# Attention denominators widened on ScalarE, their transposes and the pair taps moved forward, in a two-layer graph kernel

**Profile.** How to read it: one execution, slowest core, us unless ns; L and a number is a source line. 1 busy time by engine, 2 the same in 40 slices (tenths; PEclk the granted TensorE clock), 3 DMA queues, 4 the chain that set the end, 5 groups by cost and what they waited for, 6 DMA issues and landing times. The chain is left out here.

```text
span 674.5 us, 14946 instructions
## 1 busy us (share of the span) xinstructions
PE 597.0 (89%) x4962; PEld 517.4 (77%) x4962; DVE 505.6 (75%) x966; ACT 474.7 (70%) x1534; POOL 471.3 (70%) x347
## 2 busy tenths in 40 slices
PE   3367698989899998989899898989899998999984
PEld 2257597978788797878788797979787887978783
DVE  2364578797988979787878979797879879785422
ACT  2156494959688695949598795959497796959431
POOL 6915376886869696876868696878868695964243
PEclk9568598999999999989999999999899999999998
DMA  5935181543627181634527191725337181800000
GB/s 172 232 108 97 32 188 33 157 94 110 130 84 165 31 201 39 176 68 122 112 94 156 31 218 31 180 54 159 78 102 145 57 177 32 193 28 2 17 18 16
DMA packets 51392, 69.79 MB, mean 103 GB/s; under 512 B 4523, under 2 KB 38852, under 8 KB 47140
## 3 DMA queue, kind: packets, MB, share of 16 engines
q1 hardware_dynamic: 51364, 69.44, 42.5%
HBM read 48.25 MB, written 20.97 MB: 103 GB/s over the span
## 5 line engine op out<-in xcount | busy, mean ns | idle before, releaser
L516 ACT ACTIVATE prob<-prob,minus_max 128x128 f32<-128x128 f32 x512 | 198.0, 396 | 15.3 <-DVE minus_max L760 15.3
L410 POOL TENSOR_TENSOR prob<-prob,neg 128x1024 f32<-128x1024 f32 x64 | 157.6, 2463 | 5.0
L406 POOL TENSOR_TENSOR prob<-adj_t,we 128x1024 f32<-128x1024 f32 x64 | 124.2, 1941 | 28.8 <-PE ps_t L1014 24.1
L516 ACT ACTIVATION_READ_ACCUMULATOR prob<-prob,minus_max 128x1 f32 x512 | 100.3, 196 | 0.0
L725 DVE TENSOR_TENSOR prob<-ps_s,prob 128x1024 f32<-128x1024 f32 x48 | 57.8, 1203 | 36.1 <-PE ps_s L955 36.1
L974 PE MATMUL ps<-h_hi,w_hi 128*128 128x256 f32 (+1 forms) x272 | 82.0, 301 | 2.3 <-POOL h_lo L420 2.3
L527 ACT ACTIVATE probT<-ps_t 128x512 f32<-128x512 f32 x128 | 69.1, 596 | 20.5 <-PE ps_t L1014 20.5
L760 DVE TENSOR_REDUCE minus_max<-prob 128x8 f32<-128x1024 f32 x64 | 77.7, 1214 | 1.2
L974 PE MATMUL ps<-h_hi,w_lo 128*128 128x256 f32 (+1 forms) x272 | 78.0, 287 | 0.0
L974 PE MATMUL ps<-h_lo,w_hi 128*128 128x256 f32 (+1 forms) x272 | 77.9, 287 | 0.0
L1014 PE MATMUL ps_t<-ident,prob 128*128 128x128 f32 x512 | 69.3, 279 | 2.3 <-ACT probT L527 2.3
(11 more groups left out here) (194 smaller groups left out, 1693.8 us busy)
## 6 DMA issues: line engine op xcount, KB each, us to landing
Q<-qk_dram SPq DMA_DIRECT2D x64, 256.0 KB, 4.8
qk_dram<-q_split SPq DMA_DIRECT2D x16, 512.0 KB, 2.8
qk_dram<-k_split SPq DMA_DIRECT2D x16, 512.0 KB, 3.4
K<-qk_dram SPq DMA_DIRECT2D x32, 256.0 KB, 7.0
K<-qk_dram SPq DMA_DIRECT2D x64, 128.0 KB, 7.6
xt<-in_x_dram SPq DMA_DIRECT2D x16, 256.0 KB, 4.3
adj_t<-in_adj_dram SPq DMA_DIRECT2D x16, 256.0 KB, 2.7
xr<-in_x_dram SPq DMA_DIRECT2D x16, 256.0 KB, 2.8
```

What stands on the lines that cost most here:

```text
L406: gp.tensor_tensor(prob[:, b], adj_t[:, parity, b].unsqueeze(1).broadcast_to([P, H, P]), we[:, :].unsqueeze(2).broadcast_to([P, H, P]), AL ...
L410: gp.tensor_tensor(prob[:, b], prob[:, b], neg[:, b].unsqueeze(1).broadcast_to([P, H, P]), ALU.add).then_inc(edge_made, 1)
L516: last = nc.scalar.activation(prob[:, b, h], prob[:, b, h], ACT.Exp, bias=minus_max[:, b, h:h + 1], accum_out=sums[:, b, h:h + 1])
```

**Timings so far.**

| | us |
|---|---|
| median of 3 runs | 676.44 (674.59 to 678.78) |
| the profiled execution, its own time | 676.26 |
| its span in the profile | 674.5 |
| PE busy | 597.0 (89%) |
| DVE busy | 505.6 (75%) |
| ACT busy | 474.7 (70%) |
| POOL busy | 471.3 (70%) |

**Task.**

```python
h = relu(layernorm(x))                                   # layer 0, 8 heads of 16
scores = q @ k.T / sqrt(16) + adj * W_e                  # per head, masked where adj == 0
x = x + (softmax(scores) @ v) @ W_o.T

h = relu(layernorm(x))                                   # layer 1
c = relu(bn(conv17(relu(bn(conv1(h))))) + h)             # 17 taps along the nodes
s = h @ w_se.T + b_se
nmp = (exp(-dist(s)) * adj) @ relu(h @ w_msg.T + b_msg)
gi, gh = [c, nmp] @ w_ih.T + b_ih, h @ w_hh.T + b_hh
r, z = sigmoid(gi_r + gh_r), sigmoid(gi_z + gh_z)
n = tanh(gi_n + r * gh_n)
x = x + (1 - z) * n + z * h
```

**Modification.** Five things move; no instruction is added or dropped.

1. The widening of the reciprocals goes from VectorE (a copy) to ScalarE (an activation with Copy), behind `n_hi` and ahead of the last `probT` copy. The last reciprocal goes between the last two instructions of `even_columns`.
2. On TensorE the four transposes of `rden_wide` come right behind the transposes of the last graph, ahead of pair taps 3 to 5 and the next group's first scores.
3. All pair taps come ahead of the output projection, and the gate pass on `n_hi`, `n_lo` of `gin` ahead of the passes that need `c_lo`.
4. On VectorE `y` comes ahead of `row_max` and `x2`, and `c_lo` ahead of the second layer norm's moments. On ScalarE `ghn` comes ahead of `c_hi`.
5. At the top of TensorE's step the transposes of the adjacency matrix come ahead of those of `xn2`.

```diff
@@ ScalarE @@
                     nc.scalar.activation(n_hi[:, :], ps_nmp, ACT.Copy).then_inc(n_hi_made, 1)
+                if has(t):
+                    groups(act, rden_made, t, G)
+                    groups(act, spread_full, t - 1)
+                    nc.scalar.activation(rden_wide[:, :, :],
+                                         rden[:, :, :].rearrange("p b h -> p (b h)").unsqueeze(2)
+                                         .broadcast_to([P, G * H, HD]), ACT.Copy).then_inc(rden_widened, 1)
                 copy_probT(3)
...
-                    groups(act, y_made, l)
-                    groups(act, gin_full, l - 1)
-                    nc.scalar.activation(c_hi[:, :], y[:, :], ACT.Relu).then_inc(c_hi_made, 1)
                     groups(act, ghn_full, l)
                     groups(act, rg_made, l - 1)
                     nc.scalar.activation(ghn[:, :], ps_ghn, ACT.Identity,
                                          bias=vec[:, V_HH + 2:V_HH + 3]).then_inc(ghn_made, 1)
+                    groups(act, y_made, l)
+                    groups(act, gin_full, l - 1)
+                    nc.scalar.activation(c_hi[:, :], y[:, :], ACT.Relu).then_inc(c_hi_made, 1)
@@ VectorE, even_columns @@
                     V_.scalar_tensor_tensor(odd_res[:, :, :], odd_sub[:, :, :], minus_scale[:, :],
                                             res_halves[:, :, :, 1], ALU.mult, ALU.add).then_inc(odd_res_made, 1)
+                    denominator(t, 3)
                     V_.scalar_tensor_tensor(y_halves[:, :, :, 0], y_halves[:, :, :, 0], scale12[:, 1:2],
                                             res_halves[:, :, :, 0], ALU.mult, ALU.add)
@@ VectorE, step @@
                 even_columns()
-                denominator(t, 3)
...
-                widen_denominators(t)
...
                     V_.tensor_tensor(aT[:, :], ps_av, aT[:, :], ALU.mult).then_inc(aT_made, 1)
+                if has(l):
+                    groups(dve, conv2_full, l)
+                    groups(dve, odd_res_made, l)
+                    V_.scalar_tensor_tensor(y_halves[:, :, :, 1], ps_pairs, scale12[:, 1:2], odd_res[:, :, :],
+                                            ALU.mult, ALU.add).then_inc(y_made, 1)
                 row_max(p, 0)
...
                     V_.tensor_tensor(x2[:, q].rearrange("p b n -> p (b n)"), ps_wo,
                                      xr[:, :, :].rearrange("p b n -> p (b n)"), ALU.add).then_inc(x2_made, 1)
                 if has(l):
-                    groups(dve, conv2_full, l)
-                    groups(dve, odd_res_made, l)
-                    V_.scalar_tensor_tensor(y_halves[:, :, :, 1], ps_pairs, scale12[:, 1:2], odd_res[:, :, :],
-                                            ALU.mult, ALU.add).then_inc(y_made, 1)
-                if has(t):
-                    groups(dve, x2_made, t)
-                    moments(x2[:, q], st2, mv2, stats2, moments2, t, 1)
-                if has(l):
                     groups(dve, c_hi_made, l)
                     groups(dve, gin_full, l - 1)
                     V_.scalar_tensor_tensor(c_lo[:, :], y[:, :], 0.0, c_hi[:, :].bitcast(F32),
                                             ALU.max, ALU.subtract).then_inc(c_lo_made, 1)
+                if has(t):
+                    groups(dve, x2_made, t)
+                    moments(x2[:, q], st2, mv2, stats2, moments2, t, 1)
@@ TensorE @@
                 if has(l):
-                    groups(pe, xn2_made, l)
-                    groups(pe, y_made, l - 1)
-                    transposes(ps_h2T, xn2).then_inc(h2T_full, 1)
                     if has(t):
                         count(pe, edge_added, t * G + 1)
                     groups(pe, probT_made, t - 1, 2 * G)
                     transposes(ps_adjT, adj_t[:, 1 - q]).then_inc(adjT_full, 1)
+                    groups(pe, xn2_made, l)
+                    groups(pe, y_made, l - 1)
+                    transposes(ps_h2T, xn2).then_inc(h2T_full, 1)
...
                 weigh(2)
                 flip(3)
-                pair_taps(3, 6)
...
-                scores(p, 0, 1 - q)
                 if has(t):
                     groups(pe, rden_widened, t)
                     groups(pe, out_made, t - 2)
...
                     last.then_inc(spread_full, 1)
+                pair_taps(3, 6)
...
+                scores(p, 0, 1 - q)
                 weigh(3)
-                pair_taps(6, 7)
+                pair_taps(6, EVEN_TAPS)
                 if has(t):
                     groups(pe, aT_made, t)
...
                     last.then_inc(wo_full, 1)
-                pair_taps(7, EVEN_TAPS)
...
                     three(ps_z, W_IZ1, n_parts, False, False)
+                    groups(pe, edge_added, t, G)
+                    groups(pe, cand_made, l - 1)
+                    three(ps_gin, W_IN1, n_parts, True, False)
                     groups(pe, c_lo_made, l)
                     three(ps_r, W_IR0, c_parts, False, True).then_inc(r_full, 1)
                     three(ps_z, W_IZ0, c_parts, False, True).then_inc(z_full, 1)
-                    groups(pe, edge_added, t, G)
-                    groups(pe, cand_made, l - 1)
-                    three(ps_gin, W_IN1, n_parts, True, False)
                     three(ps_gin, W_IN0, c_parts, False, True).then_inc(gin_full, 1)
```

More of the change, by code:

```diff
@@ L732, in even_columns @@
                 def even_columns():
[L735 to L749, removed]
+                    if has(l):
+                        groups(dve, even_full, l)
+                        groups(dve, odd_made, l)
+                        V_.tensor_tensor(odd_sub[:, :, :], ps_even, odd[:, :, 1:HALF + 1], ALU.add)
+                        groups(dve, c_lo_made, l - 1)
+                        groups(dve, c_hi_made, l - 1)
+                        V_.tensor_tensor(y_halves[:, :, :, 0], ps_even, odd[:, :, 0:HALF], ALU.add
+                                         ).then_inc(odd_added, 1)
+                        groups(dve, odd_added, l)
+                        groups(dve, res_made, l)
+                        V_.scalar_tensor_tensor(odd_res[:, :, :], odd_sub[:, :, :], minus_scale[:, :],
+                                                res_halves[:, :, :, 1], ALU.mult, ALU.add).then_inc(odd_res_made, 1)
+                    denominator(t, 3)
+                    if has(l):
+                        V_.scalar_tensor_tensor(y_halves[:, :, :, 0], y_halves[:, :, :, 0], scale12[:, 1:2],
+                                                res_halves[:, :, :, 0], ALU.mult, ALU.add)
                 def low_qk(n):
@@ L767, in denominator @@
                         V_.reciprocal(rden[:, b], sums[:, b]).then_inc(rden_made, 1)
[L769 to L776, removed]
                 if has(l):
@@ L1123, in step @@
                 flip(3)
-                pair_taps(3, 6)
-                if isinstance(t, int) and t == -1:
-                    setup(2, EARLY)
-                scores(p, 0, 1 - q)
                 if has(t):
@@ L1135, in step @@
                     last.then_inc(spread_full, 1)
+                pair_taps(3, 6)
+                if isinstance(t, int) and t == -1:
+                    setup(2, EARLY)
+                scores(p, 0, 1 - q)
                 weigh(3)
-                pair_taps(6, 7)
+                pair_taps(6, EVEN_TAPS)
                 if has(t):
```

**Forecast.** TensorE was taken to bound the kernel. An xn2 gain of perhaps 0.2 us plus 0.6 us slack brought its transposes about 0.75 us earlier a step; 15 x 0.75 = 11 us, so 676.4 - 11 = 665 us, range 655 to 673.

**After the run.**

| | before | after |
|---|---|---|
| median, us | 675.52 (673.05 to 678.78, 4 runs) | 650.12 (648.27 to 650.41, 4 runs) |
| the profiled execution's span, us | 674.5 | 648.6 |
| PE busy, us | 597.0 (89%) | 594.3 (92%) |
| DVE busy, us | 505.6 (75%) | 461.9 (71%) |
| ACT busy, us | 474.7 (70%) | 483.9 (75%) |

What follows compares the result with a forecast made beforehand.

Steps and rivals of the forecast that it cites:

- TensorE bounds the kernel: Where the change acts, TensorE is busy nearly without a break; its one large wait is before the output projection.
- its wait of 1.6 us a step in front of the output projection nearly goes: TensorE's wait for VectorE's aT product, 20.7 us in 13 steps, was to nearly vanish.
- the pair taps fill what the earlier product leaves: Pair taps moved ahead of the projection give TensorE work for most of the wait left by the earlier aT product.
- The widening costs ScalarE about 0.6 us in a hole: The copy leaves VectorE, 2.37 us, and fills part of ScalarE's 1.73 us of idleness with about 0.6 us.
- The way to a slower kernel: Widening takes 2.4 us on ScalarE, delaying probT copy and transposes: 1.3 us a step net, 685 us; slower by over 1%: 0.05.
- The aT product comes 1.0 us sooner: On VectorE, aT comes some 1.0 us earlier, not 2.4, as it then waits for the next group's first scores.
- c_lo ahead of the second norm's moments uses up that us: On VectorE, c_lo, 0.99 us, now precedes the moments, so they start about where they did.
- xn2 gains perhaps 0.2 us: The second norm's normalised output comes perhaps 0.2 us earlier, as GpSimd is free sooner for its rstd.
- 0.6 us of slack between xn2 and its transposes: Normalising ends at 342.25, transposes begin at 342.89; with this slack the transposes come about 0.75 us earlier a step.
- the GpSimd term: The perhaps 0.2 us that xn2 gains because GpSimd is free sooner for the second norm's rstd.
- The ceiling of 24 us: Most the change could win: TensorE's wait before the projection, 15 steps x 1.6 us; the whole was not expected.

**Why the prediction was wrong.**

The direction was right, the size was not: 665 us with a range from 655 to 673, against 650.12 measured; a gain of 25.4 us where 11 were forecast.

**The main cause of the outcome** is that VectorE's widening copy stood blocked by GpSimd. In the kernel before it takes 2.37 us in every steady step, from SBUF to SBUF, beside a GpSimd addition of 2.43 us, and ends just behind it; with GpSimd idle it takes 0.42 us. ScalarE does the same in 0.65 us, also while GpSimd works. With the widening moved alone the kernel took 655.20 us, with everything but the widening 679.13 us. With the whole change and a copy of only 64 columns from SBUF put where the widening had stood, it took 674.44 us; with that copy read from PSUM, 649.30 us.

Point by point:

- *TensorE bounds the kernel, and its wait of 1.6 us a step in front of the output projection nearly goes.* Right. That wait was 20.7 us in 13 steps; of it only 0.2 us a step is left, in front of weight loads. TensorE's gaps fell from 1.8 to 0.2 us a step. That the pair taps fill what the earlier product leaves is right too: with the widening moved alone 0.8 us of the wait stayed.
- *The widening costs ScalarE about 0.6 us in a hole.* Right: 0.65 us, done as TensorE begins the last graph's transposes. But the hole was misread: the 1.73 us of idleness lie behind the last probT copy, and the change puts the widening ahead of it, where ScalarE had 1.14 us. That was enough as well. The way to a slower kernel, 2.4 us on ScalarE as on VectorE, had no ground: the 2.4 us were GpSimd's addition. Its price was also added up wrongly: 1.3 us a step more than is won would be 15 x 1.3 = 19.5 us on top of 676.4, or 696 us; 685 is 19.5 us on top of the forecast of 665. The copy was read as 2.37 us of holding VectorE, which was so; why it was so long I did not ask, and so what its wait for GpSimd set off was not priced.
- *The aT product comes 1.0 us sooner.* Right: 1.18 us, and for the reason given, as VectorE then sits idle for 1.27 us until TensorE delivers the next group's first scores.
- *c_lo ahead of the second norm's moments uses up that us, so the moments start where they did.* Right, 0.13 us sooner, though c_lo (the subtraction that makes it) took 1.31 us for the 0.99 assumed, as it still meets the end of an addition.
- *xn2 gains perhaps 0.2 us, as GpSimd is free sooner for its rstd.* **This is the step that failed:** xn2 was ready 0.81 us sooner, so the term was put at a quarter of what it measured. The copy had also held up the first norm's moments, for which GpSimd waits ahead of its last edge addition; without it that addition ended 2.24 us sooner. So GpSimd was free when the second norm's moments came (rstd's first operation started 0.38 us sooner), and that operation took 0.21 us instead of 0.65, as VectorE's c_lo no longer ran beside it. That time on this chain counts in full was shown by lengthening it: one more GpSimd operation of 1.02 us in front of rstd made the step 0.99 us longer and the kernel 663.57 us. How the 0.81 us divide is read from the two traces, and no run isolates it.
- *0.6 us of slack between xn2 and its transposes are taken up.* Right: 0.64 us before, 0.05 after. With 0.81 that makes the 1.40 us by which the transposes start sooner, where 0.75 were summed. A step became 1.72 us shorter; of the 0.97 us that the forecast lacked, 0.61 are the GpSimd term, 0.04 the slack, and 0.32 come behind the transposes.
- *Not in the sum.* Behind the transposes another 0.24 us are won up to the next products (from the start of the last graph's transposes they come at 15.12 us, where it was 16.76): before, a VectorE gate instruction of 0.42 us had collided with GpSimd's r * ghn and taken 1.54 us, and h_lo, which the products wait for, stood behind it. Another 0.08 us are spread over the rest of the step. And two steps of before lost 1.25 us each to a granted clock of 1.2 GHz that began in the wait for aT. All of this is read from the two traces alone, and nothing of it was isolated by a run.
- *The ceiling of 24 us* was the wait of 1.6 us times 15. The gain of 25.4 us passed it, so it was no ceiling: a step gains behind the transposes too, and the two falls of the clock, 2.5 us in the profiled execution, were not in it. I had put it out of reach on account of the mis-sized GpSimd term.

The parts don't add. Moving the widening alone gives 19.3 us, everything but the widening costs 4.7 us, each against the kernel before that ran beside it, and together they give 25.4. With everything but the widening c_lo starts 0.4 us into a GpSimd addition that the widening has made late, and takes 2.54 us for 0.66; with c_lo behind the second norm's moments again that kernel took 663.77 us, 12.7 us less than the kernel before. So the reordering can win about half of the gain without touching the widening, as long as c_lo does not stand in the way. In the whole change the addition is over sooner and c_lo loses 0.65 us only. Whether the whole change would be better still with c_lo behind the moments was not tried.

**What to carry to other kernels.**

When an instruction takes several times what the same instruction takes elsewhere in the trace, look at which other engine's instruction ends just ahead of its end: its length is then a wait, and moving it, or having it read from PSUM, wins far more than its work. Price the removal of such an instruction through every engine that stands behind it, here GpSimd, whose own work came 2.2 us sooner and set off the next link. And test a reordering beside the change that moves the collisions: the same order was worth 6 us with the copy gone and cost 5 us with it there.

The changed kernel still holds such instructions. The last one of even_columns, 128x256 with both tensor inputs in SBUF, takes 1.98 us in the median and 0.43 at the least; in the step shown it runs from 315.23 to 317.18 us and ends 0.29 us behind a GpSimd multiplication. What moving it is worth was not tried.

**What the runs showed of the hardware.**

- A VectorE copy from SBUF that started behind a GpSimd addition of 2.44 us ended only behind it, whatever its size. 64 columns, started 0.12 us into the addition, took 2.36 us and ended 0.05 us behind it; 512 columns, started 0.35 us into it, took 2.37 us and ended 0.29 us behind it. Clear of GpSimd they took 0.19 and 0.42 us, so the size shows in what is left to do behind the addition. From PSUM 64 columns took 0.22 us at the same moment.
- A two-input VectorE instruction with both inputs in SBUF (c_lo) took 0.66 us when it started ahead of GpSimd's instruction, and 0.99, 1.22, 1.31 or 2.54 us by where in GpSimd's addition it started: the earlier, the longer it took. The reading of it is the same rule of the Trainium skill ("SBUF — State Buffer", "Who interferes with whom"), that an instruction with two SBUF inputs waits for a GpSimd instruction that reads SBUF; the traces agree, with an end 0.54 to 0.56 us behind GpSimd's wherever it started within the addition (339.93 against 339.39 us before, 325.57 against 325.02 after, 340.31 against 339.77 with everything but the widening).
- GpSimd is held up too. Its addition of a 128x4 tile (the first operation of rstd) took 0.65 us in the kernel before, where c_lo had started 0.41 us ahead of it, and 0.21 us after, where c_lo was over.
- In two of twelve steps the granted clock fell to half within a single idle stretch of TensorE of 1.68 us, near its end; in the other ten the same wait had no such fall. With waits of 0.95 us, twice a step, the kernel with everything but the widening showed no fall between 120 and 568 us.
